# Graph layer on one core: row groups 0 and 1 aggregated together over node chunks 0 to 2

### What is the reference?

```python
h = jnp.maximum(_layernorm(x, axis=-1), 0.0)            # x: 4096 x 128, adj: 4096 x 4096, f32
def _cxin_conv(x, a, eps, W, b):
    ax = a @ x
    h = ax + (1.0 + eps[0]) * ax
    for i in range(3):
        h = jax.nn.relu(h @ W[i].T + b[i])
    return h
out1 = _cxin_conv(h, adj, eps1, W1, b1)
out2 = _cxin_conv(x2, adj, eps2, W2, b2)
return x + jnp.concatenate((out1, out2), axis=1) @ Wm.T + bm
```

### What was edited?

Groups 0 and 1 take chunks 0 to 2 in turn (0 and 1 on chunk 0, 0 and 1 on chunk 1, 0 and 1 on chunk 2); then group 0 takes chunks 3 to 7, and then group 1 does. While both are open, group 0 accumulates in two banks that belong to the layers otherwise. TensorE takes the h products of a tile directly after its x2 products. From step 3 to step 8, each step prepares the feature chunk one below its number. The order of the first loads and of the first statistics on VectorE is changed, the filling matmuls go from 9 and 6 to 10 and 4, group 0's layers move to steps 11 to 15, and group 2 is written out so that it can carry what belongs to groups 0 and 1. Left out below are the parts that only rename the index of a tile to that of a step, and the new arguments of `take_aggregate`.

```diff
 STAGE = 4
 LAYERS = 3
 LN_EPS = 1e-5
-WARM = 9
+WARM = 10
 X2, H = 0, 1
...
     EARLY = [(t, p) for t, n in PIECES.items() for p in range(n - 1)]
     EVACS = 2 * (LAYERS + 1)
     BATCHES = ((0,), (1,), (2, 3), (4, 5), (6, 7))
+    PAIRED = 3
+    ORDER = ([(g, t) for t in range(PAIRED) for g in (0, 1)] + [(0, t) for t in range(PAIRED, TILES)]
+             + [(1, t) for t in range(PAIRED, TILES)])
+    SECOND = TILES + PAIRED
     BATCH_COLS = 2 * KB_TILE
     assert x.shape == (P, KBS * P) and GROUPS * ROWS == x_t.shape[1] and TILES % RING == 0
...
         acc = [bank("acc_x2"), bank("acc_h")]
         layer_ps = [[bank(f"layer_ps{i}{b}") for b in (X2, H)] for i in range(2)]
+        first_acc = layer_ps[1]
         merge_ps = bank("merge_ps")
         HALVES = (slice(0, ROWS // 2), slice(ROWS // 2, ROWS))
...
             return g * (TILES // RING) + t // RING + 1
-        def pieces(t):
-
-            n = PIECES.get(t, 1)
-            return [(p * KB_TILE // n, KB_TILE // n, EARLY.index((t, p)) if p < n - 1 else None) for p in range(n)]
+        def pieces(s):
+
+            n = PIECES.get(s, 1)
+            return [(p * KB_TILE // n, KB_TILE // n, EARLY.index((s, p)) if p < n - 1 else None) for p in range(n)]
+
+        def load_piece(queue, s, k, n, early):
+            g, t = ORDER[s]
+            cols = slice(k * ROWS, (k + n) * ROWS)
+            queue.dma_start(adj_raw[:, s % RING, cols], adj_tiles[g, t, :, cols]).then_inc(
+                adj_landed[s % RING] if early is None else early_landed[early], 16)
         block = ctx.enter_context(nc.Block())
...
                     sp.wait_ge(norm_done, c - STAGE + 1)
                 sp.dma_start(x_raw[:, c % STAGE, :], x[:, c * CHUNK:(c + 1) * CHUNK]).then_inc(x_landed[c % STAGE], 16)
-            for t in range(TILES):
-                if t > 0:
-                    load_x2(t)
-                for k, n, early in pieces(t):
-                    if t >= RING:
-                        sp.wait_ge(adj_lo_done, t - RING + 1)
-                    cols = slice(k * ROWS, (k + n) * ROWS)
-                    sp.dma_start(adj_raw[:, t % RING, cols], adj_tiles[0, t, :, cols]).then_inc(
-                        adj_landed[t % RING] if early is None else early_landed[early], 16)
-                for c in {1: (1,), 2: (2, 3), 4: (4, 5), 6: (6, 7)}.get(t, ()):
+            load_x2(0)
+            for piece in pieces(0)[1:]:
+                load_piece(sp, 0, *piece)
+            for s in range(1, 2 * TILES):
+                if s >= RING:
+                    sp.wait_ge(adj_lo_done, s - RING + 1)
+                for piece in pieces(s):
+                    load_piece(sp, s, *piece)
+                for c in {1: (1,), 2: (2, 3), 4: (4, 5), 7: (6, 7)}.get(s, ()):
                     load_x(c)
-                if t == RING - 1:
+                if s < TILES:
+                    load_x2(s)
+                if s == TILES:
                     sp.dma_start(eps_sb[:, :], eps.to_broadcast([P, 2])).then_inc(small_landed, 16)
                     sp.dma_start(bias[:, :], biases).then_inc(small_landed, 16)
                     sp.dma_start(w_raw[:, :], weights_t).then_inc(w_landed, 16)
-            with sp.Fori(1, GROUPS) as g:
+            with sp.Fori(2, GROUPS) as g:
                 for t in range(TILES):
                     load_tile(g, t)
...
                 act.dma_start(out_t[:, rows(g)], y_sb[:, :]).then_inc(res_in_y_out, 16)
-            act.dma_start(x2_raw[:, 0, :], x2[:, 0:CHUNK]).then_inc(x2_landed[0], 16)
             act.dma_start(x_raw[:, 0, :], x[:, 0:CHUNK]).then_inc(x_landed[0], 16)
+            load_piece(act, 0, *pieces(0)[0])
             act.wait_ge(act_scratch_set, 1)
             act.activation(act_scratch[:, 0:1], act_scratch[:, 1:2], ACT.Sqrt)
             split_x2(0)
-            for n, piece in enumerate(pieces(0)):
-                split_piece(0, *piece)
-                if n == 2:
-                    root_of_variance(0)
+            split_piece(0, *pieces(0)[0])
+            root_of_variance(0)
+            split_piece(0, *pieces(0)[1])
+            split_piece(0, *pieces(0)[2])
+            normalize(0)
+            split_h(0)
+            split_piece(0, *pieces(0)[3])
+            split_piece(1, *pieces(1)[0])
+            split_piece(1, *pieces(1)[1])
             split_x2(1)
-            split_piece(1, *pieces(1)[0])
-            normalize(0)
-            split_piece(1, *pieces(1)[1])
-            split_h(0)
-            for t in range(2, TILES):
-                split_x2(t)
-                if t in (2, 3, 5, 7):
-                    root_of_variance(batch_of(t - 1))
-                for piece in pieces(t):
-                    split_piece(t, *piece)
-                normalize(t - 1)
-                split_h(t - 1)
-                if t == 5:
+            root_of_variance(1)
+            split_piece(2, *pieces(2)[0])
+            normalize(1)
+            split_h(1)
+            split_piece(2, *pieces(2)[1])
+            root_of_variance(2)
+            for s in range(3, 2 * TILES):
+                split_piece(s, *pieces(s)[0])
+                if s <= TILES:
+                    split_x2(s - 1)
+                    normalize(s - 1)
+                    split_h(s - 1)
+                if s in (4, 6):
+                    root_of_variance(s // 2 + 1)
+                if s == TILES + 1:
                     act.wait_ge(w_landed, 16)
                     act.activation(w_hi[:, :], w_raw[:, :], ACT.Copy).then_inc(w_hi_done, 1)
-            normalize(TILES - 1)
-            split_h(TILES - 1)
-            load_residual(0)
-            act.wait_ge(small_landed, 32)
-            act.wait_ge(scale_done, 2)
-            act.wait_ge(h_lo_done, TILES - 1)
-            with act.Fori(1, GROUPS) as g:
+                    load_residual(0)
+                    act.wait_ge(small_landed, 32)
+                    act.wait_ge(scale_done, 2)
+                    act.wait_ge(h_lo_done, TILES)
+                if s in (SECOND, SECOND + 1):
+                    take_aggregate(0, (X2, H)[s - SECOND], first_acc, SECOND)
+                if s >= SECOND + 3:
+                    for b in (X2, H):
+                        take_layer(0, s - SECOND - 3, b)
+            for t in range(TILES):
+                split_tile(2, t)
+                if t == 0:
+                    for b in (X2, H):
+                        take_layer(0, LAYERS - 1, b)
+                if t == 1:
+                    act.wait_ge(act_lo_done, EVACS)
+                    for b in (X2, H):
+                        take_aggregate(1, b)
+                    store(0)
+                    load_residual(1)
+                if 3 <= t < 3 + LAYERS:
+                    for b in (X2, H):
+                        take_layer(1, t - 3, b)
+            store(1)
+            load_residual(2)
+            with act.Fori(3, GROUPS) as g:
                 for t in range(TILES):
                     split_tile(g, t)
                     if t < 2:
...
                 dve.tensor_tensor(chunk(feat_lo, X2, c), x2_raw[:, c % STAGE, :], chunk(feat_hi, X2, c),
                                   ALU.subtract).then_inc(x2_lo_done, 1)
-            def moments(n):
+            def statistics(n):
                 for i, c in enumerate(BATCHES[n]):
                     dve.wait_ge(x_landed[c % STAGE], 16 * (c // STAGE + 1))
                     for k in range(KB_TILE):
                         dve.bn_stats(stats[:, i * KB_TILE + k, :],
                                      x_raw[:, c % STAGE, k * P:(k + 1) * P]).then_inc(stats_done, 1)
+
+            def moments(n):
+
                 for k in range(batch_cols(n)):
                     dve.wait_ge(stats_done, nodes_before(n) + k + 1)
                     dve.bn_aggr(mean_var[:, k, :], stats[:, k, :]).then_inc(moments_done, 1)
...
             dve.memset(act_scratch[:, :], 1.0).then_inc(act_scratch_set, 1)
             dve.memset(warm[:, :].bitcast(F32), 0.0).then_inc(warm_set, 1)
+            statistics(0)
             split_x2(0)
-            first, second, third, fourth = pieces(0)
-            split_piece(0, *first)
             moments(0)
-            split_piece(0, *second)
-            split_piece(0, *third)
+            split_piece(0, *pieces(0)[0])
             deviations(0)
-            split_piece(0, *fourth)
-            split_x2(1)
+            split_piece(0, *pieces(0)[1])
+            split_piece(0, *pieces(0)[2])
+            split_h(0)
+            split_piece(0, *pieces(0)[3])
             split_piece(1, *pieces(1)[0])
             split_piece(1, *pieces(1)[1])
-            split_h(0)
+            statistics(1)
             moments(1)
-            for t in range(2, TILES):
-                split_x2(t)
-                if t in (2, 3, 5, 7):
-                    deviations(batch_of(t - 1))
-                for piece in pieces(t):
-                    split_piece(t, *piece)
-                split_h(t - 1)
-                if t in (2, 4, 6):
```

(127 more changed lines are left out.)

### What does the profiler show before the change?

The page is one execution under the profiler, slowest core; times in us unless marked ns, Lnnn a source line. Parts: engine busy times, 40 slices in busy tenths (PEclk is TensorE's granted clock), DMA queues, the critical chain, the costliest instruction groups (busy, mean ns, idle before and its releaser), DMA issues.

```text
span 415.5 us, 4798 instructions
## 1 busy us (share of the span) xinstructions
PE 406.4 (98%) x1739; PEld 324.7 (78%) x1739; DVE 238.6 (57%) x309; ACT 183.2 (44%) x185; POOL 0.2 (0%) x4
## 2 busy tenths in 40 slices
PE   7989899999999999999999999999999999999997
PEld 3657778888888888888888888888888888888882
DVE  4879786754466727566085752675456572746403
ACT  4777792541633416353245514244163341636101
POOL 0000000000000000000000000000000000000000
PEclk9999999999999999999999999999999999999999
DMA  7997548348163562555455372834816356240100
GB/s 265 404 410 286 204 154 350 129 126 322 42 267 107 221 227 101 202 202 190 163 182 194 129 256 97 286 118 147 308 56 247 114 218 223 104 200 0 51 2 25
DMA packets 15127, 76.12 MB, mean 183 GB/s; under 512 B 1936, under 2 KB 2192, under 8 KB 7312
## 3 DMA queue, kind: packets, MB, share of 16 engines
q1 hardware_dynamic: 12384, 71.31, 46.6%
q10 hardware_dynamic: 2736, 4.72, 3.4%
HBM read 73.93 MB, written 2.10 MB: 183 GB/s over the span
## 4 chain that ended last, share of the span: by engine, by line
PE 86%; ACT 5%; DVE 5%; DMA 2%; SPq 1%; issue 0%; DVEq 0%; ACTq 0%
PE acc_h L480 38%; PE acc_x L480 37%; PE layer_ps L528 7%; ACT adj_hi L227 3%; PE merge_ps L528 2%; DVE adj_lo L369 2%; DMA adj_raw<-adj_tiles 2%; ACT act_full L249 1%; PE layer_ps L566 1%; DVE stats L382 1%; DVE feat_lo L412 1%; DVE mean_var L386 0%; SPq L198 0%; ACT feat_hi L232 0%; PE merge_ps L572 0%
## 5 line engine op out<-in xcount | busy, mean ns | idle before, releaser
L342 DVE TENSOR_TENSOR adj_lo<-adj_raw,adj_hi 128x2048 fp32r<-128x2048 f32 x56 | 127.6, 2289 | 71.6 <-ACT adj_hi L217 71.5
L217 ACT ACTIVATE adj_hi<-adj_raw 128x2048 fp32r<-128x2048 f32 x56 | 105.5, 1909 | 30.5 <-issue 30.4
L480 PE MATMUL acc_x<-adj_hi,feat_hi 128*128 128x512 f32 x256 | 101.9, 398 | 3.9 <-ACT adj_hi L227 2.9
L480 PE MATMUL acc_x<-adj_hi,feat_lo 128*128 128x512 f32 x256 | 100.3, 392 | 0.0
L480 PE MATMUL acc_h<-adj_hi,feat_hi 128*128 128x512 f32 x256 | 99.8, 390 | 0.4 <-DVE feat_lo L412 0.4
L480 PE MATMUL acc_h<-adj_hi,feat_lo 128*128 128x512 f32 x256 | 99.6, 389 | 0.0
L268 ACT ACTIVATE act_full<-layer_ps,bias 128x512 f32<-128x512 f32 x42 | 28.9, 689 | 102.7 <-PE layer_ps L528 102.5
L480 PE MATMUL acc_x<-adj_lo,feat_hi 128*128 128x512 f32 x256 | 70.5, 394 | 0.5 <-DVE adj_lo L369 0.3
L480 PE MATMUL acc_h<-adj_lo,feat_hi 128*128 128x512 f32 x256 | 68.6, 390 | 0.0
L480 PEld LDWEIGHTS acc_x<-adj_hi,feat_hi 128*128 128x128 f32 x256 | 48.5, 189 | 16.5 <-issue 3.9
L480 PEld LDWEIGHTS acc_x<-adj_lo,feat_hi 128*128 128x128 f32 x256 | 47.8, 189 | 12.8 <-DVE adj_lo L369 3.2
(11 more groups left out here) (50 smaller groups left out, 152.5 us busy)
## 6 DMA issues: line engine op xcount, KB each, us to landing
adj_raw<-adj_tiles SPq DMA_DIRECT2D x61, 1024.0 KB, 4.8
x_raw<-x SPq DMA_DIRECT2D x14, 256.0 KB, 8.2
adj_raw<-adj_tiles SPq DMA_DIRECT2D x4, 512.0 KB, 8.8
x_res<-x_t ACTq DMA_DIRECT2D x8, 256.0 KB, 3.7
y_t<-y_sb ACTq DMA_DIRECT2D x7, 256.0 KB, 2.6
adj_raw<-adj_tiles SPq DMA_DIRECT2D x4, 256.0 KB, 5.3
x_raw<-x ACTq DMA_DIRECT2D x2, 256.0 KB, 4.5
w_raw<-weights_t SPq DMA_DIRECT2D x1, 512.0 KB, 12.1
```

Of the source, the lines that this page charges most:

```text
L217: act.activation(adj_hi[:, t % RING, :], adj_raw[:, t % RING, :], ACT.Copy).then_inc(adj_hi_done, 1)
L342: dve.tensor_tensor(adj_lo[:, t % RING, :], adj_raw[:, t % RING, :], adj_hi[:, t % RING, :], ALU.subtract).then_inc(adj_lo_done, 1)
L480: mm = pe.matmul(acc[b][:, :], feat[:, b, kb * P:(kb + 1) * P], rows, start=(kb == 0 and not lo_tile and feat is feat_hi), stop=(kb == KBS ...
```

### What were the times without the change?

| | us |
|---|---|
| median of 3 runs | 417.67 |
| lowest and highest run | 417.43, 417.79 |
| the profiled execution's own time | 417.25 |
| its span in the trace | 415.5 |
| TensorE busy with matmuls | 406.4 (98%) |
| VectorE busy | 238.6 (57%) |
| ScalarE busy | 183.2 (44%) |
| share of TensorE in the chain that ended last | 86% |
| shares of ScalarE, VectorE, DMA in that chain | 5%, 5%, 2% |

### What happened to the run time?

Change in run time: -1.0%.

The changed kernel takes 413.30 us (median; 413.14 to 413.46) against 417.68 us before: ratio 0.9898, 95% interval 0.9885 to 0.9912, a gain of 4.4 us. The prediction was 416.2 us with a range of 413.8 to 418.0: the right direction, but the gain is about three times the forecast one.

The account below looks back on a forecast made before the run. The prediction took TensorE to bound the kernel, with VectorE pacing the start. Loss at the start was to go from 4.6 us to about 3.1 us, a gain of 1.5 us: 416.2 us, range 413.8 to 418.0.

Parts of the forecast that it names:

- What limits the kernel: Whole kernel: TensorE bounds it, 221 matmuls in 50 us between 60 and 110 us without idle time; only the start can move.
- That VectorE's unchanged work would go on setting the pace: Start: VectorE, its total work the same, remains the pacer; eighth adjacency split finished at about 52 us, against 53.4 us before.
- That a tile without new features behind each of the first three chunks lets the features be made ahead: Chunks 0-2: pairing two row groups puts such tiles there, so that the features of chunks 3-7 can be made ahead.
- The sum of what is lost after, 3.1 us: TensorE's start: 4.6 us lost before the change, about 3.1 us after, a gain of 1.5 us.
- 4.6 us lost before: TensorE short of its pace: 2.5 us between 20 and 30 us, 1.4 between 40 and 52, 0.7 between 10 and 15.
- The cost of the new beginning, about 1 us for the wait for h of chunk 0: After TensorE's first tile: h's low part estimated at 12 us, tile 0's fourth piece after it, about 1 us lost.
- The way to a slower kernel: Early TensorE gaps add up and paired two-chunk statistics delay the fourth tile's split: about 419 us; chance of slower 0.15.

Follow-up runs that it names:

- run 221: Not a follow-up run: "run" is a verb here, both kernels run 221 matmuls in 50 us from 60 us on.

### Why was the prediction right in direction and wrong in size?

**What limits the kernel: right.** From 60 us on both kernels run 221 matmuls in 50 us without a gap; only the stretch in which group 0 also makes the features can be won. The kernel before had done group 0's work at about 60 us, the changed one the same number of matmuls 4.2 us earlier, and the measured gain is 4.4 us (417.68 to 413.30), where 1.5 us was forecast (416.2 us).

**That VectorE's unchanged work would go on setting the pace: wrong, and this is the step that failed.** The prediction let VectorE finish its eighth adjacency split at about 52 us, against 53.4 us before, because it has the same work mixed in. It finished it at 50.0 us (47.73 + 2.29). About 1.2 us of that lead is order, as two low splits of x2 now come after it. The rest is not less work but less waiting, and that needs no pairing. With only the statistics and square roots of chunks 4 to 7 moved in the kernel before, VectorE has the same work ahead of its eighth split and finished it at 49.5 us. With the pairing kept and these put back, it finished at 55.1 us. The eighth splits of the changed kernel, of the moved schedule without pairing, and of the pairing with the old schedule:

```profile
47.73 2.29 DVE L407 TENSOR_TENSOR adj_lo<-adj_raw,adj_hi 128x2048 fp32r<-128x2048 f32 x1
```

```profile
47.16 2.29 DVE L371 TENSOR_TENSOR adj_lo<-adj_raw,adj_hi 128x2048 fp32r<-128x2048 f32 x1
```

```profile
52.82 2.29 DVE L407 TENSOR_TENSOR adj_lo<-adj_raw,adj_hi 128x2048 fp32r<-128x2048 f32 x1 [0.76 <-ACT adj_hi L239]
```

The waits of VectorE from 30 us to its eighth split show the difference: 3.9 us in the kernel before, 0.2 us with the moved schedule alone (the third line), none in the changed kernel.

```profile
DVE adj_lo L369 <- ACT adj_hi L227: 3.2, 4, 1.1
DVE feat_lo L374 <- ACT feat_hi L232: 0.6, 1, 0.6
```

```profile
DVE feat_lo L414 <- ACT feat_hi L255: 0.2, 1, 0.2
```

So VectorE was not short of time before; it stood in a ring of waits with ScalarE. ScalarE reached the square root of the variance up to 2.5 us before VectorE had the statistics (9.7 us in four waits between 10 and 60 us), with the next adjacency split behind the root in its program. That split came late, VectorE waited for it and for what ScalarE did after it, and took the next statistics late in turn. Three of TensorE's four waits for the high split (1.38, 0.20 and 1.10 us of 2.9 us in all) are for a split that stood right behind such a root. In the changed kernel VectorE works from 30 to 50 us without waiting, and TensorE does not wait for it there. The Trainium skill, "TensorE: Matmul & The Clock Gate", section "Architectural detail: the array is 16× 32×32, not 1× 128×128", says that ScalarE's and VectorE's queues are strictly first in, first out. By that rule a split whose tile has landed can't pass a waiting root; this trace agrees: the load of the sixth tile was issued at 21.64 us and took 7.7 us, yet ScalarE stood idle for 2.54 us before the root at 36.30 us, and the split ran only after it, at 36.41 us:

```profile
36.30 0.21 ACT L237 ACTIVATE root<-variance 128x8 f32<-128x8 f32 x1 [2.54 <-DVE variance L389]
36.41 1.90 ACT L227 ACTIVATE adj_hi<-adj_raw 128x2048 fp32r<-128x2048 f32 x1
```

In the changed kernel the statistics of chunks 4 to 7 are taken a step earlier and the roots stand behind the step's feature work, so ScalarE waits at a root twice between 10 and 60 us and not four times.

**The main cause: the schedule first, the pairing second.** The kernel before with only the statistics and roots of chunks 4 to 7 moved, and no pairing, took 414.84 us (2.6 us won, 0.9936 of the kernel before). The changed kernel with only those put back took 416.28 us (1.2 us won, 0.9969). Both together took 413.30 us. So 2.6 us (alone) to 3.0 us (on top of the pairing) hang on the schedule, and 1.2 to 1.5 us on the pairing with its new beginning; the two parts nearly add up. The pairing fills the stretch of 20 to 30 us: 44 matmuls there, 33 without pairing in either schedule, 35 with a pair on chunk 0 alone. The pairing was not run apart from what came with it (the h products directly after the x2 products, the new order of the first loads and statistics, the filling matmuls).

**That a tile without new features behind each of the first three chunks lets the features be made ahead: half right.** The pair on chunk 1 is needed, the one on chunk 2 is not. With chunks 0 and 1 paired and chunk 2 not, the kernel took 413.43 us, the same. With chunk 0 alone it took 417.21 us: TensorE waited 2.81 us for chunk 2's x2 and then ran about 3 us at the lower clock (granted clock 0.83 over the 10 us from 30 us on, against 1.00). What the pair on chunk 0 is worth was not run.

**The sum of what is lost after, 3.1 us: mis-sized.** The prediction took the loss from 4.6 to 3.1 us, about the 1.4 us by which it let VectorE's eighth split come earlier, without adding it up from single waits. In the same three stretches that were counted as 4.6 us lost before (10 to 15, 20 to 30 and 40 to 52 us), the changed kernel loses 0.9 us (18 matmuls where 22 fit between 10 and 15 us, none in the other two). That is 3.7 us of the 4.4 us; the rest lies outside these stretches.

**The cost of the new beginning, about 1 us for the wait for h of chunk 0: near in size by the 25th matmul, nothing in the end, and for another reason.** h of chunk 0 was ready at 12.8 us, near the 12 us estimated, and TensorE, which came to it at 13.80 us, did not wait for it. What was not foreseen is that the first adjacency piece reached ScalarE at 7.45 us, so the first real matmul starts at 8.23 us and not at 6.24 us. By the 25th matmul 0.8 us of that is left (16.74 against 15.97 us), at the 49th nothing (22.18 against 22.30 us). Two fewer filling matmuls behind the first real one and no wait for h of chunk 1 (0.43 us before) help to make it up; no run takes these apart, nor the new order of the loads. The filling matmul that was added stands where TensorE waits anyway.

**The way to a slower kernel: it did not happen.** The two-chunk statistics do stand ahead of the fourth tile's split, where ScalarE waits 3.6 us for the variance, but TensorE was still busy with the tiles of chunk 1 and came to the fourth tile at 27.62 us, just as its high split was ready; it lost 0.2 us, waiting for the low split, which ended at 29.89 us. By these times an earlier TensorE would have waited longer there; its late beginning hid part of the delay.

### What carries over to other kernels?

Idle time of two engines that feed a third can be a ring of waits between them and not a lack of capacity: before counting work, look at what the feeding engines themselves wait for, and at which ready instruction stands behind each wait in their program. A small instruction that needs a long chain on another engine belongs behind the bulk work of its step, and its inputs a step earlier. When a change reorders and restructures at once, run the reorder alone: here it held 2.6 us of 4.4 without any of the new structure, and one pair fewer in the structure cost nothing, while two fewer lost the whole gain.

### What did the hardware show that was not expected?

Behind a wait of 2.81 us in the middle of full work (the run with a pair on chunk 0 alone) TensorE's granted clock fell, and not at once: the first matmuls behind it still started 0.23 us apart (30.58 to 32.04 us), and then about 3 us ran at 0.43 us apart, until 35.4 us, with a granted clock of 0.50 between 33 and 35 us and a mean of 0.83 between 30 and 40 us. The changed kernel, without that wait, reads 1.00 in the same stretch. 512 columns in 0.43 us are the level of 1.2 GHz, in 0.23 us nearly that of 2.4 GHz. The Trainium skill, "TensorE: Matmul & The Clock Gate", section "Part 1: The HAM clock gate (the "warmup" mystery)", describes the same two levels, with the lower one as the default that activity lifts; this run agrees, as the upper level came back during matmuls without a gap. The waits of 1.38 and 1.10 us in the kernel before left the granted clock at 1.00.

At the start the same thing shows. In the changed kernel the filling matmuls start 0.43 us apart at first and 0.26 and 0.21 us apart at their end (4.19, 4.45 and 4.66 us); then TensorE is idle for 3.19 us, and the first real matmuls start 0.43 us apart again, with a granted clock of 0.77 between 5 and 10 us. But the kernel before reads 1.00 there, and its matmuls from 6.81 to 8.97 us also start 0.43 us apart, so at the very start the spacing tells the level and the granted clock does not.
